# New issue orders on every engine and new PSUM homes in a pipelined patch-embedding, attention and mixing kernel

### What does this kernel compute?

```python
h = patches @ W.T + b + pos                                    # 768 -> 256
n = layernorm(h)
h = h + softmax(causal((n @ qk @ n.T) / 16)) @ n @ ov
x = layernorm(h); x_prev = x shifted by one token, zero first
xr = mu_r * x + (1 - mu_r) * x_prev
xk = mu_k * x + (1 - mu_k) * x_prev
out = h + sigmoid(xr @ W_r.T) * (square(relu(xk @ W_k.T)) @ W_v.T)
```

### What does the change do?

All `step` orders are replaced. `FIRST` goes from -1 to -2, and TensorE's `step` now begins where the old one had its second half, so that a piece can stand with `s` instead of `s + 1`. Five kinds of results change homes: the raw scores from psD to psA, the projection `k` from psA to psD, the token-layout `h` and the projection `r` from psD to psB, and `q` from psB to psD. The waits in `freed` follow the homes. No instruction is added or taken away in the steady state. Cut to the orders and homes, without the lines of the waits:

```diff
-FIRST, PEELED, UNROLL = -1, 5, 2
+FIRST, PEELED, UNROLL = -2, 5, 2
...
+                row_of_y(s + -2)
+                store(s + -4)
+                line_y(s + -1)
...
+                xr_low(s + -4, 0)
+                rstd_x(s)
+                xr_low(s + -4, 1)
                 kk_low(s + -4, 0)
                 kk_low(s + -4, 1)
-                patches_low(s + 2)
                 xk_low(s + -3, 0)
                 xk_low(s + -3, 1)
+                patches_low(s + 2)
                 result(s + -4, 0)
                 result(s + -4, 1)
-                xr_low(s + -3, 0)
-                rstd_x(s + 1)
                 rstd_y(s + -1)
-                xr_low(s + -3, 1)
...
-                    copy(h[a.side()][:, 2 * j:2 * j + 2, :], psD[0:TT, j, :].rearrange("p (t d) -> p t d", t=2)
+                    copy(h[a.side()][:, 2 * j:2 * j + 2, :], psB[0:TT, j, :].rearrange("p (t d) -> p t d", t=2)
...
-                    act.activation(kk[:, c, :], psA[:, c, 0:PAIR], ACT.Relu).then_inc(s_relu, 1)
+                    act.activation(kk[:, c, :], psD[:, c, 0:PAIR], ACT.Relu).then_inc(s_relu, 1)
...
+                by_token(s, 1)
+                xr_high(s + -4, 1)
+                values_high(s + -1, 0)
+                if s.off == 3:
+                    for n in range(2, 5):
+                        weight_high(n)
+                h2T_copy(s + -3, 0)
                 relu(s + -4, 0)
-                values_high(s + -1, 0)
-                xr_high(s + -4, 1)
                 square(s + -4, 0)
+                square_high(s + -4, 0)
                 load(s + 3)
+                patches(s + 2, 0)
+                values_high(s + -1, 1)
                 exps(s + -1, 0, 0)
                 exps(s + -1, 0, 1)
+                h2T_copy(s + -3, 1)
+                relu(s + -4, 1)
                 exps(s + -1, 1, 0)
-                values_high(s + -1, 1)
+                turned_high(s + -1, 0)
                 exps(s + -1, 1, 1)
-                relu(s + -4, 1)
-                turned_high(s + -1, 0)
-                h2T_copy(s + -3, 1)
                 embedded(s + 1, 0)
-                patches(s + 2, 0)
-                turned_high(s + -1, 1)
+                square(s + -4, 1)
                 if s.off == 0:
                     for n in range(2):
                         weight_high(n)
                 xn_high(s, 0)
-                square_high(s + -4, 0)
                 xn_high(s, 1)
-                square(s + -4, 1)
                 previous_k(s + -3, 0)
+                turned_high(s + -1, 1)
                 patches(s + 2, 1)
+                patches(s + 2, 2)
+                embedded(s + 1, 1)
                 square_high(s + -4, 1)
-                embedded(s + 1, 1)
                 previous_k(s + -3, 1)
+                previous_r(s + -3, 0)
                 xk_high(s + -3, 0)
-                previous_r(s + -3, 0)
-                xk_high(s + -3, 1)
                 tanh(s + -4, 0)
                 q_high(s, 0)
+                xk_high(s + -3, 1)
+                previous_r(s + -3, 1)
+                by_token(s + 1, 0)
                 tanh(s + -4, 1)
-                previous_r(s + -3, 1)
                 q_high(s, 1)
-                by_token(s + 1, 0)
-                by_token(s + 1, 1)
                 xr_high(s + -3, 0)
-                patches(s + 2, 2)
-                if s.off == 2:
-                    for n in range(2, 5):
-                        weight_high(n)
-                h2T_copy(s + -2, 0)
...
-                        dve.tensor_tensor_reduce(P[:, i, lo:hi], psD[0:TT, i, lo:hi],
+                        dve.tensor_tensor_reduce(P[:, i, lo:hi], psA[0:TT, i, lo:hi],
...
-                maxima(s + -1, 0)
-                maxima(s + -1, 1)
-                variance("X", s)
-                if s.off == 0:
-                    for n in range(2):
-                        centre(n)
-                variance("Y", s + -2)
-                values_low(s + -1, 0)
-                values_low(s + -1, 1)
-                inverse(s + -1)
                 x2_shifted(s + -3, 0)
-                turned_low(s + -1, 0)
                 x2_scaled(s + -3, 1)
                 if s.off == 0:
                     for n in range(2):
                         weight_low(n)
                 xn(s, 0)
+                turned_low(s + -1, 0)
+                xn(s, 1)
+                xn_low(s, 0)
+                inverse(s + -1)
+                xn_low(s, 1)
                 x2_shifted(s + -3, 1)
-                xn(s, 1)
+                mix_k(s + -3, 0)
                 turned_low(s + -1, 1)
-                xn_low(s, 0)
-                xn_low(s, 1)
                 patches(s + 2, 0)
                 second_h(s + -1, 0)
-                mix_k(s + -3, 0)
                 mix_k(s + -3, 1)
+                statistics_y(s + -1, 0)
+                mix_r(s + -3, 0)
                 second_h(s + -1, 1)
-                mix_r(s + -3, 0)
-                statistics_y(s + -1, 0)
+                q_low(s, 0)
                 gated(s + -4, 0)
-                q_low(s, 0)
-                gated(s + -4, 1)
+                mix_r(s + -3, 1)
                 statistics_y(s + -1, 1)
                 q_low(s, 1)
-                mix_r(s + -3, 1)
+                patches(s + 2, 2)
+                gated(s + -4, 1)
                 statistics_x(s + 1, 0)
                 statistics_x(s + 1, 1)
+                variance("Y", s + -1)
                 if s.off == 2:
                     for n in range(2, 5):
                         weight_low(n)
                 x2_scaled(s + -2, 0)
-                patches(s + 2, 2)
+                variance("X", s + 1)
+                if s.off == -1:
+                    for n in range(2):
+                        centre(n)
+                maxima(s, 0)
+                values_low(s, 0)
+                values_low(s, 1)
+                maxima(s, 1)
...
-                    to_d(psB, m, (qkH, qkL), (xnTH, xnTL)).then_inc(s_q, 1)
+                    freed(pe, (a + 1, s_hT, DC, m + 1), (a + -4, s_relu, DC, m + 1), (a + -1, s_ql, DC, m + 1))
...
-                    to_d(psD, m, (WrH, WrL), (xrH, xrL)).then_inc(s_r, 1)
+                    to_d(psB, m, (WrH, WrL), (xrH, xrL)).then_inc(s_r, 1)
...
-                    to_d(psA, m, (WkH, WkL), (xkH, xkL)).then_inc(s_k, 1)
+                    freed(pe, (a + 3, s_ql, DC, m + 1), (a + 4, s_hT, DC, m + 1), (a + -1, s_relu, DC, m + 1))
...
-                turn_h2(s + -3, 1)
-                turn_exp(s + -1, 1)
-                row_x(s)
-                embeds(s + 1, 1, range(3), ())
-                embeds(s + 1, 1, range(3, PC), ())
-                attention(s + -1, 0)
-                project_r(s + -4, 0)
-                attention(s + -1, 1)
-                project_q(s, 0)
-                project_r(s + -4, 1)
-                project_kv(s + -4, 0)
-                project_kv(s + -4, 1)
-                project_q(s, 1)
-                by_token(s + 1, 0)
-                turn_h2(s + -2, 0)
                 by_token(s + 1, 1)
+                values(s, 0)
                 project_k(s + -3, 0)
-                values(s, 0)
                 scores(s, 0)
+                values(s, 1)
                 scores(s, 1)
-                values(s, 1)
+                turn_h2(s + -2, 1)
                 project_k(s + -3, 1)
                 embeds(s + 2, 0, range(3), (0, 1))
+                embeds(s + 2, 0, range(3, PC), (2,))
                 turn_exp(s, 0)
-                embeds(s + 2, 0, range(3, PC), (2,))
+                row_x(s + 1)
+                embeds(s + 2, 1, range(3), ())
+                turn_exp(s, 1)
+                embeds(s + 2, 1, range(3, PC), ())
+                attention(s, 0)
+                project_r(s + -3, 0)
+                project_r(s + -3, 1)
+                project_q(s + 1, 0)
+                attention(s, 1)
+                project_kv(s + -3, 0)
+                by_token(s + 2, 0)
+                project_q(s + 1, 1)
+                turn_h2(s + -1, 0)
+                project_kv(s + -3, 1)
```

More of the change, by code:

```diff
@@ L256, in step @@
             def step(s):
-                store(s + -3)
-                line_y(s)
-                row_of_y(s)
+                row_of_y(s + -2)
+                store(s + -4)
+                line_y(s + -1)
             schedule(sp, prologue, step)
@@ L388, in xn_high @@
                     if due(a.times(2)):
-                        act.wait_ge(s_v, a.times(2))
+                        act.wait_ge(s_sc, a.times(2))
                     act.wait_ge(s_xn, a.times(DC, c + 1))
@@ L394, in q_high @@
                 if a.exists():
-                    if due(a.times(2)):
-                        act.wait_ge(s_sc, a.times(2))
                     act.wait_ge(s_q, a.times(DC, c + 1))
-                    copy(qH[:, c, :], psB[:, c, 0:PAIR]).then_inc(s_qh, 1)
+                    copy(qH[:, c, :], psD[:, c, 0:PAIR]).then_inc(s_qh, 1)
             def values_high(a, i):
@@ L465, in tanh @@
```

(44 more changed lines are left out.)

### Where does the old version spend its time?

How to read it: one execution, slowest core, us unless ns; L and a number is a source line. 1 busy time by engine, 2 the same in 40 slices (tenths; PEclk the granted TensorE clock), 3 DMA queues, 4 the chain that set the end, 5 groups by cost and what they waited for, 6 DMA issues and landing times.

```text
span 817.0 us, 18041 instructions
## 1 busy us (share of the span) xinstructions
PE 797.4 (98%) x5668; PEld 786.0 (96%) x5668; DVE 651.6 (80%) x1781; ACT 572.1 (70%) x1321; POOL 393.4 (48%) x394
## 2 busy tenths in 40 slices
PE   8999999999999999999999999999999999999986
PEld 7899999999999999999999999999999999999975
DVE  3788888788788788788888788888788878787883
ACT  4565768767677777677777677777677777676775
POOL 2222454543454544454543454544454543553586
PEclk9999999999999999999999999999999999999999
DMA  8322221222221222221222221222221222101111
GB/s 281 119 71 87 82 80 59 83 79 98 98 79 49 88 79 98 98 79 48 90 79 98 98 79 47 91 79 98 98 79 46 92 79 98 39 22 41 41 60 59
DMA packets 20475, 66.77 MB, mean 82 GB/s; under 512 B 5856, under 2 KB 7904, under 8 KB 16480
## 3 DMA queue, kind: packets, MB, share of 16 engines
q10 hardware_dynamic: 6496, 38.23, 13.0%
q1 hardware_dynamic: 13952, 28.21, 10.1%
HBM read 53.48 MB, written 12.95 MB: 81 GB/s over the span
## 4 chain that ended last, share of the span: by engine, by line
PE 92%; DVE 3%; POOL 1%; issue 1%; ACT 1%; DMA 1%; POOLq 0%; ACTq 0%; DVEq 0%
PE psD L807 14%; PE psD L809 14%; PE psD L808 13%; PE psA L807 8%; PE psA L808 8%; PE psA L809 8%; PE psB L807 6%; PE psB L809 6%; PE psB L808 6%; PE psD L845 3%; PE psC L927 2%; PE psA L902 2%; PE psB L855 1%; DMA gate<-in_L_tok_W 1%; DVE psB L620 0%
## 5 line engine op out<-in xcount | busy, mean ns | idle before, releaser
L312 POOL TENSOR_TENSOR kkL<-kk,kkH 128x392 fp32r<-128x392 f32 x64 | 66.2, 1035 | 188.6 <-ACT kkH L348 188.6
L807 PE MATMUL psD<-patH,WpH 128*128 128x392 f32 x384 | 136.8, 356 | 3.1 <-DVE patL L559 1.5
L809 PE MATMUL psD<-patH,WpL 128*128 128x392 f32 x384 | 130.9, 341 | 0.0
L808 PE MATMUL psD<-patL,WpH 128*128 128x392 f32 x384 | 130.7, 340 | 0.0
L686 DVE TENSOR_TENSOR psC<-psC,rowY 128x392 f32<-128x392 f32 x64 | 60.7, 948 | 60.1 <-ACT h2T L348 60.0
L295 POOL TENSOR_TENSOR rstdX<-var_epsX,minus_half 98x4 f32<-98x4 f32 x32 | 33.3, 1040 | 129.9 <-DVE var_epsX L596 129.9
L312 POOL TENSOR_TENSOR xrL<-xr,xrH 128x392 fp32r<-128x392 f32 x64 | 66.6, 1042 | 47.5 <-ACT xrH L348 47.5
L348 ACT ACTIVATE patH<-pix 128x784 fp32r<-128x784 f32 x96 | 82.1, 857 | 0.0
L348 ACT ACTIVATE qH<-psB 128x392 fp32r<-128x392 f32 x64 | 31.8, 497 | 71.6 <-PE psB L809 71.6
L283 POOL TENSOR_TENSOR patL<-pix,patH 128x784 fp32r<-128x784 f32 x32 | 62.3, 1948 | 36.2 <-ACT patH L348 36.2
L807 PEld LDWEIGHTS psD<-patH,WpH 128*128 128x128 f32 x384 | 72.1, 188 | 4.4 <-issue 2.2
(11 more groups left out here) (127 smaller groups left out, 2795.3 us busy)
## 6 DMA issues: line engine op xcount, KB each, us to landing
pix<-in_x ACTq DMA_DIRECT2D x30, 1176.0 KB, 5.2
rowY<-lineY SPq DMA_DIRECT2D x32, 392.0 KB, 3.3
out<-gate SPq DMA_DIRECT2D x32, 392.0 KB, 2.4
pix<-in_x SPq DMA_DIRECT2D x3, 392.0 KB, 5.1
pix<-in_x SPq DMA_DIRECT2D x1, 1176.0 KB, 5.2
lineY<-rstdY_shift SPq DMA_DIRECT2D x32, 3.1 KB
kk<-in_L_tok_W ACTq DMA_DIRECT2D x1, 256.0 KB, 4.4
gate<-in_L_tok_W ACTq DMA_DIRECT2D x1, 256.0 KB, 6.8
```

The costliest lines, as they stand in the source:

```text
L312: pool.tensor_tensor(o[:, c, :], full[:, c, :], high[:, c, :].bitcast(F32), ALU.subtract).then_inc(s_done, 1)
L807: pe.matmul(o, lh, rh, start=first, stop=False)
L808: pe.matmul(o, lh, rl, start=False, stop=False)
L809: return pe.matmul(o, ll, rh, start=False, stop=last)
```

### How long did it take before?

| | before |
|---|---|
| median of 3 runs | 818.73 us (818.71 to 821.57) |
| profiled execution | 818.78 us, span 817.0 us, granted clock 0.999 |
| TensorE matmuls | 797.4 us busy (98%) |
| VectorE | 651.6 us (80%) |
| ScalarE | 572.1 us (70%) |
| GpSimd | 393.4 us (48%) |
| chain that ended last | 92% TensorE, 3% VectorE, 1% each GpSimd, ScalarE, DMA and issue |

### What did the forecast say?

TensorE was taken to bound the kernel, with about 790 of 817 us fixed. 818.7 + 1 (loop) + 0.5 (start) + 1.4 (drain) gave about 821.5 us; predicted 821 us, range 815.5 to 826.

### Faster or slower?

Change in run time: +0.22%.

The changed kernel takes 822.45 us (median of 10 executions, 820.68 to 823.49); the kernel before, timed beside it, takes 820.14 us (818.62 to 821.57). The ratio is 1.0022, with a 95% interval of 1.0014 to 1.0031: slower by about 2.3 us. TensorE is busy for 801.6 us of a span of 821.5 us, in the slowest of the ten executions (823.49 us).

What follows compares the result with a forecast made beforehand.

Steps and rivals of the forecast that it cites:

- 1 us for the loop: Steady state on TensorE: breaking up clusters of transposes was to lose 0.03 us a step, 1 us in all.
- 0.5 us for the start: Start: ScalarE makes one more patch copy before the second half of the first embedding, about 0.5 us lost.
- 1.4 us for the drain: Drain: second scores one values group nearer the transposes of the exponentials, 1.4 us less cover for two pairs, half counted.
- No gain in the full stretch: Steady state: TensorE is busy for all 200.00 us from 400 to 600 us, so no gain and a small loss.
- a group inside a cluster pays nearly the same: Transposes on TensorE: a lone group of three costs 0.20 us, next matmul's pitch 0.26 not 0.18; clustered groups nearly the same.
- No new stall in the loop: Loop: distances from a TensorE producer to the matmul needing its copies stay as long or longer, so no new stall.
- The waits for xrL stay, give or take 1 us: TensorE's waits for xrL: results and low parts keep their order on GpSimd, so 5.4 us stay, within 1 us.

### Why was the prediction right?

**The forecast: about the same time, a little slower, 821 us.** The measured time is 822.45 us, the ratio 1.0022. The main cause is the step of the looped part: with the same matmuls and without a wait it takes 24.650 us in place of 24.557, which is 2.4 us over 26 steps, and the two kernels are 2.4 us apart (821.1 and 818.66 us) when a filler of 26 transposes in the drain (the end, where no new pair comes in) keeps the clock from falling in nearly all executions of both. What was won while the pipeline fills and what was lost in the drain cancel, 1.2 us each.

That the sum came out so near is partly luck. It added 1 us for the loop, 0.5 us for the start and 1.4 us for the drain, 2.9 us in all; the traces show 2.4 us more, 1.2 us less and 1.2 us more, 2.4 us in all. The loop was put 1.4 us too low and the start 1.7 us too high. And the sum began at 818.7 us, which the kernel before takes when its clock doesn't fall; both measured medians stand about 1.4 us above their level without a fall, which changes the time and not the distance.

**No gain in the full stretch, and a loss by scattered transposes.** The mechanism was right, but it is only about half of the loss. The step was put at 0.03 us longer, 1 us in all, and it is 0.093 us longer. With the clusters of transposes broken up in the kernel before, so that it leaves them in six places a step as the changed kernel does, its step grew by 0.047 us; no run tells what they cost in the changed kernel itself. That a group inside a cluster pays nearly the same is borne out: a group of `h` takes 0.44 us up to the next group of its cluster, against 0.36 us up to an ordinary matmul that is then 0.09 us late. Putting the two score groups side by side again in the changed kernel, with the values behind them, took 0.033 us off its step: values between scores ran at 119.7 ns a matmul, against 116.9 in the kernel before, which the prediction didn't look for. The attention matmuls are another 0.02 us slower, and that stays unexplained; so does the mechanism behind the values, since no row shows what they wait for.

**No new stall in the loop.** Right: TensorE is busy for all 200 us from 300 to 500 us. How near it was to one is shown by moving the changed kernel's transposes back into clusters on TensorE alone: two new waits in each step, steps of 26.28 us and 870 us in all.

**The start: 0.5 us lost to one more patch copy on ScalarE.** Wrong in sign. The changed kernel is 1.2 us ahead at pair 3, and the copy is not seen as a cost: up to pair 2 the two kernels, both with the filler, are within 0.14 us of each other. The step that failed, one more patch copy on ScalarE, looked at the order of one engine and not at the homes: the kernel before had a wait of 1.2 us there, of the embedding for the maxima of scores in the same psD, and with the scores in psA it is gone. That it makes the gain is read from the two traces, no run isolated it.

**The drain: 1.4 us, since the second scores stand nearer to the exponentials.** Near in size (with the filler in both, the changed kernel is 1.3 us behind at the end of pair 31's scores and values and 2.5 us behind at that pair's projection of `r`, so 1.2 us are lost between), and TensorE's waits between scores and attention did grow, from 1.6 us (for the low parts of the turned exponentials) to 2.6 us (for the exponentials). But the cover on TensorE isn't the whole cause. With the scores put back side by side the waits were 2.9 us, since ScalarE had the exponentials behind the second values; with that undone too they were 3.2 us, now for VectorE. Which of the three engines' orders makes the 1.2 us stays open.

**The waits for xrL stay, give or take 1 us.** Right: 5.4 us before, 6.0 us after. What wasn't foreseen is that the longest of them can take the clock down. With the 26 transposes of the filler in that wait the kernel before went from 820.1 to 818.66 us and the changed one from 822.45 to 821.1 us. It costs both the same, so it neither made nor hid the difference.

### What carries over to other kernels?

Where TensorE never waits, a new order has no waiting time to win in the loop and can only move the pitch of matmuls, here by 0.03 to 0.09 us of a step of 24.6 us: look at the start-to-start time of a step over many steps, because waits and busy shares show nothing of a loss of 0.1 us. The order of one engine can't be judged by itself, at both ends of a pipeline least of all: follow the chain through all engines that it crosses, and look at which bank a piece waits for. Where TensorE waits near the end, compare the mean granted clock of both kernels' executions before a difference of 1 or 2 us is put down to the change.

### What did the runs show of the hardware?

A single wait of TensorE of 3.19 us was followed by a granted clock of 0.50 and matmuls of 392 columns at a pitch of 0.33 instead of 0.18 us. The kernel before has a wait of 2.87 us at the same place, with no fall behind it in its profiled execution; but of 21 further executions only four had a mean clock of 0.999 or 1 and took 818.6 to 818.8 us, the others had 0.994 to 0.998 and took 820.0 to 822.6 us. 26 transposes of a constant, 3.0 us of work that nothing needs, made the kernel before 1.4 us faster and its ten executions agree within 0.4 us.

The length of a wait alone doesn't tell whether the clock falls. It also fell to 0.50 behind waits of 1.4 us (the changed kernel with both score groups side by side), 1.5 and 1.6 us (the same with the exponentials put back on ScalarE) and 2.2 us (the kernel before with its transposes broken up), while a wait of 1.5 us in the drain of the changed kernel had no fall behind it in either of its two traces.

A group of transposes costs more than its own time: the ordinary matmul behind it has a pitch of 0.27 instead of 0.18 us, and with three more such exits a step of 24.56 us grew by 0.047 us. Inside a cluster nearly as much is paid: from a group of four transposes to the next group it is 0.44 us, to an ordinary matmul 0.36 us.
